# Source row numbers in one table, GpSimd's edge programs written out, and the last roots moved behind the last edge group

**Trace summary.** The page is one execution under the profiler, slowest core; times in us unless marked ns, Lnnn a source line. Parts: engine busy times, 40 slices in busy tenths (PEclk is TensorE's granted clock), DMA queues, the critical chain, the costliest instruction groups (busy, mean ns, idle before and its releaser), DMA issues. The chain is left out here.

```text
span 4284.7 us, 73985 instructions
## 1 busy us (share of the span) xinstructions
PE 3135.3 (73%) x17579; PEld 2557.1 (60%) x17579; DVE 2906.2 (68%) x12639; ACT 2178.4 (51%) x4662; POOL 2780.4 (65%) x2322
## 2 busy tenths in 40 slices
PE   1444444437777687878999998979998677777799
PEld 1433333336666455555666666669997566666698
DVE  3766666658886998966555555556665777777577
ACT  1322222225444787874544444446665354444698
POOL 4777777767777554237777777623334588887443
PEclk9666666657776899999999999989999687788899
DMA  8544444457776887745776767668785233333786
GB/s 306 101 92 91 90 91 90 90 139 203 202 197 166 206 226 199 216 155 123 150 149 149 151 149 152 141 185 245 245 245 177 33 42 43 42 43 39 222 273 231
DMA packets 440713, 652.37 MB, mean 152 GB/s; under 512 B 75786, under 2 KB 229534, under 8 KB 439288
## 3 DMA queue, kind: packets, MB, share of 16 engines
q1 hardware_dynamic: 282344, 468.85, 33.8%
q0 software_dynamic: 156800, 154.58, 25.1%
q10 hardware_dynamic: 1296, 26.16, 1.5%
HBM read 364.71 MB, written 284.62 MB: 152 GB/s over the span
## 5 line engine op out<-in xcount | busy, mean ns | idle before, releaser
L745 POOL DMA_INDIRECT sums<-edges_total,edges_scatter_to x784 | 1260.1, 1607 | 402.7 <-issue 226.5
L155 DVE BATCH_NORM_STATS2 edges_stats<-edges_rows 128x6 f32<-128x128 f32 x980 | 214.9, 280 | 565.7 <-DMA edges_rows<-x,edges_index 272.4
L917 PE MATMUL edges_p_tail<-edges_msg,edges_equal 128*128 128x256 f32 (+1 forms) x1960 | 421.0, 384 | 99.6 <-ACT edges_msg L1910 66.3
L917 PEld LDWEIGHTS edges_p_tail<-edges_msg,edges_equal 128*128 128x128 f32 x1960 | 372.2, 241 | 193.9 <-issue 94.4
L205 ACT ACTIVATE edges_rows<-edges_rows,edges_shift,edges_rstd 128x128 f32<-128x128 f32 x980 | 392.1, 481 | 181.4 <-DVE edges_shift L191 124.2
L729 POOL DMA_INDIRECT edges_rows<-sums,edges_index x392 | 383.1, 977 | 153.2 <-issue 115.2
L729 POOL DMA_INDIRECT edges_rows<-in_x,edges_index x392 | 375.2, 957 | 141.8 <-issue 113.1
L729 POOL DMA_INDIRECT edges_rows<-x,edges_index x392 | 378.2, 965 | 135.2 <-issue 115.8
L2223 POOL DMA_INDIRECT dst_rows_ahead<-sums,dst_index x196 | 185.4, 946 | 322.7 <-SPq L2208 272.3
L1045 PE MATMUL edges_p_turned<-ident,edges_rows 128*128 128x128 f32 x196 | 54.1, 430 | 460.0 <-ACT edges_rows L205 460.0
L1045 PEld LDWEIGHTS edges_p_turned<-ident,edges_rows 128*128 128x128 f32 x196 | 34.7, 215 | 469.3 <-ACT edges_rows L205 378.0
(11 more groups left out here) (303 smaller groups left out, 8427.9 us busy)
## 6 DMA issues: line engine op xcount, KB each, us to landing
sums<-zeros SPq DMA_DIRECT2D x192, 264.0 KB
nodes_t<-sums SPq DMA_DIRECT2D x98, 512.0 KB, 3.7
sums<-late_first_zeros ACTq DMA_DIRECT2D x9, 2838.0 KB, 35.9
sums<-zeros SPq DMA_DIRECT2D x192, 133.0 KB
sums<-zeros SPq DMA_DIRECT2D x192, 132.0 KB
edges_t<-sums SPq DMA_DIRECT2D x98, 258.0 KB, 4.3
nodes_t<-sums SPq DMA_DIRECT2D x98, 258.0 KB, 2.9
edges_t<-sums SPq DMA_DIRECT2D x98, 256.0 KB, 3.1
```

The lines of the kernel that those rows point to most:

```text
L155: ins = dve.bn_stats(stats[:, k, :], x)
L745: pool.indirect_dma_start(table[:, :], bass.IndirectOffsetOnAxis(ap=s.to[:, at, j:j + 1], axis=0), s.total[:, at, j, :], None, compute_op= ...
L917: ins = pe.matmul(to(j), pairs(s.equal[:, b % 2, :], k)[:, j * P:(j + 1) * P], messages(k), start=(k == j), stop=(k == J - 1))
```

**Timings so far.**

| | before |
|---|---|
| median of three runs | 4274.47 us |
| the profiled execution: its time, its span | 4286.7 us, 4284.7 us |
| TensorE busy | 3135.3 us (73%) |
| VectorE (DVE) busy | 2906.2 us (68%), 12639 instructions |
| ScalarE busy | 2178.4 us (51%) |
| GpSimd (POOL) busy | 2780.4 us (65%), 2322 instructions |
| 784 scatter-adds (line 745) | 1260.1 us busy, 1607 ns each |
| 1176 gathers of edge rows (line 729) | 1136.5 us busy |
| mean granted TensorE clock | 0.844 of full speed |

**Task.**

```python
h = jnp.maximum(_layernorm(x, axis=-1), 0.0)
x = x + _L0_gnn_ref(h, ...)   # gathers h[src], h[dst]; segment_sum over src
h = jnp.maximum(_layernorm(x, axis=-1), 0.0)
x = x + _L1_gnn_ref(h, ...)   # gathers h[src]; segment_sum over dst
h = jnp.maximum(_layernorm(x, axis=-1), 0.0)
x = x + _L2_gnn_ref(h, ...)   # gathers h[row], h[col]; segment_sum over row (= src)
h = jnp.maximum(_layernorm(x, axis=-1), 0.0)
x = x + _L3_gnn_ref(h, ...)   # gathers src and dst rows; two sums over src, then the nodes' maps
```

**Change tried.**

`src_index`, a table of the source row numbers of all edges as integers, is made beside `dst_index` in the first stage. Gathers read their row numbers from the two tables; `stage_index`, its tiles and its semaphore go. `pool_edges` is one plain Python loop over all groups, so GpSimd's programs have no loop in them. A gather waits only for the rows' buffer to be free, and only from the fifth group on. `roots_of_stats` in edges3 stands behind VectorE's last edge group. (The arguments `ring` and `extra` are not used by any caller at other than their defaults.)

```diff
+        g.src_index = keep("src_index", [P, ET], I32)
...
-                dve.tensor_scalar(g.dst_index[:, :], g.dst[:, :], float(N - 1), None, ALU.min)
+                for index, key in ((g.src_index, g.src), (g.dst_index, g.dst)):
+                    dve.tensor_scalar(index[:, :], key[:, :], float(N - 1), None, ALU.min)
...
-    def gather(i, b):
-        pool.wait_ge(s.staged, RING * i + b + 1)
-        if beyond(i, b, RING):
+    def gather(grp, lo, hi):
+        if grp >= s.ring and lo == 0:
             for rows_read in used:
-                pool.wait_ge(rows_read, RING * (i - 1) + b + 1)
-        settle()
-        for j in range(J):
-            for (of, _), rows, index in zip(s.gathers, s.rows, s.index):
-                pool.indirect_dma_start(rows[:, b, j, :], None, of[:, :],
-                                        bass.IndirectOffsetOnAxis(ap=index[:, b, j:j + 1], axis=0)
-                                        ).then_inc(s.gathered[b], 16)
+                pool.wait_ge(rows_read, grp - s.ring + 1)
+            settle()
+        for j in range(lo, hi):
+            for (of, index), rows in zip(s.gathers, s.rows):
+                pool.indirect_dma_start(rows[:, grp % s.ring, j, :], None, of[:, :],
+                                        bass.IndirectOffsetOnAxis(ap=index[:, grp * J + j:grp * J + j + 1], axis=0)
+                                        ).then_inc(s.gathered[grp % s.ring], 16)
...
-    if s.totals == RING:
-        pipeline(pool, EDGE_GROUPS, [(0, gather), (4, scatter)])
+    scattered = 0
+    for grp in range(EDGE_GROUPS):
+        gather(grp, 0, J // 2)
+        if grp >= EDGE_GROUPS - extra:
+            scatter(scattered)
+            scattered += 1
+        gather(grp, J // 2, J)
+        if layer == 1:
+            due = scattered < (grp - 2) // 2
+        else:
+            due = grp >= lead
+        if due:
+            scatter(scattered)
+            scattered += 1
+    for grp in range(scattered, EDGE_GROUPS):
+        scatter(grp)
+    if layer != 1:
         pool.wait_ge(s.scattered, 16 * J * EDGE_GROUPS)
...
-def stage_index(dve, s):
...
                 norm_chain, factor_chain = Chain(norm_steps, 2), Chain(factor_steps, NORM_STEPS - 2)
-                roots_of_stats(dve, all_steps, g.stats, g.rstd, g.shift, all_w)
...
                 pipeline(dve, EDGE_GROUPS, [
-                    (0, stage_index(dve, s)), (4, stage_key(dve, s, g.src)), (2, moment),
+                    (4, stage_key(dve, s, g.src)), (2, moment),
                     (4, roots_alone), (4, cosines), (4, known_rows(dve, s, g)), (2, factors),
                     (4, select(dve, s, across, e, exp_ready)), (3, signatures)])
+                roots_of_stats(dve, all_steps, g.stats, g.rstd, g.shift, all_w)
```

More of the change, by code:

```diff
@@ L667, in makers, with edge_space @@
     return sb, sem, ps
-def edge_space(nc, ctx, phase, gathers, width, totals=RING):
+def edge_space(nc, ctx, phase, gathers, width, totals=RING, ring=RING):
     sb, sem, ps = makers(nc, ctx, phase)
@@ L678, in edge_space @@
     q.gathers = gathers
-    q.rows = [sb(f"rows{k}", [P, RING, J, t.shape[1]]) for k, (t, _) in enumerate(gathers)]
-    q.index = [sb(f"index{k}", [P, RING, J], I32) for k, _ in enumerate(gathers)]
+    q.ring = ring
+    q.rows = [sb(f"rows{k}", [P, ring, J, t.shape[1]]) for k, (t, _) in enumerate(gathers)]
     q.key = sb("key", [P, 2, J])
@@ L685, in edge_space @@
     q.equal = sb("equal", [P, 2, BLOCKS])
-    q.staged = sem("indices_staged")
-    q.gathered = [sem(f"gathered{b}") for b in range(RING)]
+    q.gathered = [sem(f"gathered{b}") for b in range(ring)]
     q.scattered = sem("scattered")
@@ L707, in total_free, with row_slot, pool_edges @@
         eng.wait_ge(s.scattered, (16 * J) * (RING * i + b + 1 - s.totals))
-def pool_edges(pool, s, g_, layer, used):
+def row_slot(s, i, b):
+    return b if s.ring == RING else (RING * i + b) % s.ring
+def pool_edges(pool, s, g_, layer, used, lead=4, extra=0):
     table = g_.T[layer]
@@ L719, in settle, with scatter @@
         pool.sem_inc(s.settled, 1)
-    def gather(i, b):
-        pool.wait_ge(s.staged, RING * i + b + 1)
-        if beyond(i, b, RING):
+    def gather(grp, lo, hi):
+        if grp >= s.ring and lo == 0:
             for rows_read in used:
-                pool.wait_ge(rows_read, RING * (i - 1) + b + 1)
-        settle()
-        for j in range(J):
-            for (of, _), rows, index in zip(s.gathers, s.rows, s.index):
-                pool.indirect_dma_start(rows[:, b, j, :], None, of[:, :],
-                                        bass.IndirectOffsetOnAxis(ap=index[:, b, j:j + 1], axis=0)
-                                        ).then_inc(s.gathered[b], 16)
-    def scatter(i, b):
-        grp = RING * i + b
-        if beyond(i, b, 1):
+                pool.wait_ge(rows_read, grp - s.ring + 1)
[5 more added lines that the diff above has]
+                                        ).then_inc(s.gathered[grp % s.ring], 16)
+    def scatter(grp):
+        if grp >= 1:
             pool.wait_ge(s.scattered, grp * (16 * J))
@@ L742, in scatter @@
         settle()
-        at = total_slot(s, i, b)
+        at = grp % s.totals
         for j in range(J):
@@ L746, in scatter @@
                                     s.total[:, at, j, :], None, compute_op=ALU.add).then_inc(s.scattered, 16)
-    if s.totals == RING:
-        pipeline(pool, EDGE_GROUPS, [(0, gather), (4, scatter)])
-        pool.wait_ge(s.scattered, 16 * J * EDGE_GROUPS)
[L751 to L760, removed]
-def stage_index(dve, s):
[L766 to L773, removed]
-def arrived(eng, s, i, b):
-    eng.wait_ge(s.gathered[b], (16 * J * len(s.gathers)) * (i + 1))
+    scattered = 0
[15 more added lines that the diff above has]
+    if layer != 1:
+        pool.wait_ge(s.scattered, 16 * J * EDGE_GROUPS)
+def arrived(eng, s, i, b):
+    each = 16 * J * len(s.gathers)
+    if s.ring == RING:
+        eng.wait_ge(s.gathered[b], each * (i + 1))
+    else:
+        eng.wait_ge(s.gathered[row_slot(s, i, b)], each * ((RING * i + b) // s.ring + 1))
 def stage_key(dve, s, keys, turned=True):
@@ L881, in of_group @@
     def of_group(i, b):
-        if beyond(i, b, RING):
-            dve.wait_ge(s.scattered, (16 * J) * (RING * (i - 1) + b + 1))
-        dve.tensor_scalar(s.to[:, b, :], g_.src_row[:, bass.ds((RING * i + b) * J, J)], 0.0, None,
+        total_free(dve, s, i, b)
+        dve.tensor_scalar(s.to[:, total_slot(s, i, b), :], g_.src_row[:, bass.ds((RING * i + b) * J, J)], 0.0, None,
                           ALU.add).then_inc(s.to_ready, 1)
@@ L945, in edges0 @@
     with ExitStack() as ctx:
-        s = edge_space(nc, ctx, "edges0", [(g.X[0], g.src), (g.X[0], g.dst)], D + 1)
+        s = edge_space(nc, ctx, "edges0", [(g.X[0], g.src_index), (g.X[0], g.dst_index)], D + 1)
         sb, sem = s.sb, s.sem
@@ L1031, in _ @@
                 pipeline(dve, EDGE_GROUPS, [
-                    (0, stage_index(dve, s)), (3, stage_key(dve, s, g.src)), (2, moment), (3, add_scores),
+                    (3, stage_key(dve, s, g.src)), (2, moment), (3, add_scores),
                     (3, first_rows(dve, s, g, across, r, row_chain, keep=g.src_row)), (3, clip),
@@ L1130, in edges1_nodes1 @@
     with ExitStack() as ctx:
-        s = edge_space(nc, ctx, "edges1", [(g.T[0], g.src)], D, TOTALS)
+        s = edge_space(nc, ctx, "edges1", [(g.T[0], g.src_index)], D, TOTALS)
         s.equal_ready = s.to_ready
@@ L1270, in add @@
                                   ALU.add).then_inc(add_ready, 1)
-            in_turn(EDGE_GROUPS, [(0, stage_index(dve, s)), (3, stage_key(dve, s, g.dst)), (4, add), (3, moment),
+            in_turn(EDGE_GROUPS, [(3, stage_key(dve, s, g.dst)), (4, add), (3, moment),
                                   (2, elu)], RING)
@@ L1705, in edges2 @@
     with ExitStack() as ctx:
-        s = edge_space(nc, ctx, "edges2", [(g.X[2], g.src), (g.X[2], g.dst)], 2 * D)
+        s = edge_space(nc, ctx, "edges2", [(g.X[2], g.src_index), (g.X[2], g.dst_index)], 2 * D)
         sb, sem = s.sb, s.sem
@@ L1807, in _ @@
                 pipeline(dve, EDGE_GROUPS, [
-                    (0, stage_index(dve, s)), (3, stage_key(dve, s, g.src, turned=False)), (2, moment),
+                    (3, stage_key(dve, s, g.src, turned=False)), (2, moment),
                     (3, known_rows(dve, s, g)), (3, compare), (3, add_weight), (4, message), (4, nodes_moment)])
@@ L1924, in edges3 @@
     with ExitStack() as ctx:
-        s = edge_space(nc, ctx, "edges3", [(g.X[3], g.src)], D + 1)
+        s = edge_space(nc, ctx, "edges3", [(g.X[3], g.src_index)], D + 1)
         sb, sem = s.sb, s.sem
```

**Forecast.** The prediction took GpSimd's program to set the pace inside an edge stage, with its steady state unchanged. Gains at stage openings summed as 11.2 + 2 = about 13 us, 4274.5 to 4261 us, range 4250 to 4275.

**Effect.** New time over old: 0.9976, so close to no change.

| | before | after |
|---|---|---|
| median, 19 runs each, timed together | 4280.63 us (4271.56 to 4289.75) | 4271.99 us (4259.77 to 4275.63) |
| ratio after to before | | 0.9976, 95% interval 0.9968 to 0.9983 |
| the profiled execution: its time, its span | 4286.7 us, 4284.7 us | 4272.04 us, 4269.9 us |
| VectorE busy, instructions | 2906.2 us, 12639 | 2876.8 us, 12346 |
| GpSimd busy, instructions | 2780.4 us, 2322 | 2784.6 us, 2322 |

The kernel is faster by 0.24%: 8.6 us by the medians, 10.3 us by the ratio (0.0024 x 4280.63; 7.3 to 13.7 us by the interval). The measured 4271.99 us lies in the forecast range of 4250 to 4275 us, 11 us above the forecast time of 4261 us. The before kernel's median over the 19 runs lies 6.2 us above that of the three runs which the forecast started from.

The account below looks back on a forecast made before the run.

Parts of the forecast that it names:

- The opening of the last edge stage: Opening of edges3: the first gather goes at about 3323.5 us, not 3334.74, taking off about 11.2 us.
- The roots should be hidden at the end: End of edges3: the roots, under 11.7 us, fit where VectorE sat idle for 28.18 us, and cost nothing.
- Openings of the second and third edge stages: Openings of edges1 and edges2: first gather no longer waits for a conversion just made, at most 1 us each.
- The first edge stage: edges0: nothing gained, since the first scatter-add waits for data that earlier gathers don't hasten.
- Straight code against a loop: GpSimd's programs in the edge stages: writing them out was doubted to cost time; the stages' body should stay as it is.
- The slower case of the prediction: Edge stages: written-out GpSimd code runs worse than a loop, costing 78 us, less 13, giving 4340 us; slower 0.13.
- the traffic beside it: edges1: its neighbours' traffic, more likely than written-out code, makes twelve instructions take 18.25 us against 17.64.

**Why the prediction was right, and where it was off.**

**Main cause.** The kernel became faster by 8.6 us (4280.63 to 4271.99 us; ratio 0.9976, interval 0.9968 to 0.9983) because the first gather of the last edge stage no longer waits for VectorE to finish the node statistics' roots. VectorE's program had 10.7 us of roots in front of the first row-number conversion, and GpSimd could start nothing before it. Measured from the last wait of the stage before, that gather started after 29.15 us before the change and after 18.10 us with it.

**The opening of the last edge stage: right, within half a microsecond.** The prediction took 11.2 us off it, letting the first gather start 0.4 us behind VectorE's first instruction of the stage and not behind the roots. The traces show 11.05 us at the first gather and 11.6 us at the first scatter-add.

**Which part did it: either one.** The change does two things to this wait, and each opens it by itself. With the roots moved behind the edge groups and nothing else changed, the kernel took 4271.79 us, against 4281.72 us of the kernel before beside it (ratio 0.9979, 0.997 to 0.9987). With the table of row numbers and straight code but the roots left in front it took 4273.63 us (ratio 0.998, 0.9971 to 0.9989). So the two don't add up: with the table there, moving the roots still brings the first scatter-add forward by 3.95 us (63.02 to 59.07 us), the part of the roots that outlasts the transfer of the first rows, and the end of the stage takes most of that back.

**"The roots should be hidden at the end": half wrong.** This is the step of the prediction that missed. VectorE's time was hidden as forecast: its last root ends at about 3955.9 us and it then idles for 19.33 us. But the prediction put the roots' cost at the end at nothing, and GpSimd wasn't left alone by them: a scatter-add beside the first three root instructions took 3.75 us instead of 1.55, and two others 1.69 and 1.89 us. The scatter-adds of the last four groups took 39.8 us, against 36.5 before, 36.2 with the roots in front and 37.3 without any roots. GpSimd's chain of scatter-adds sets the end of the stage (VectorE's first instruction of the next one starts 10.3 us behind it before the change and 10.4 us with it), so about 2.5 us of the 11 came back. In the kernel with only the roots moved the same scatter-adds took 1.77, 1.70 and 1.88 us and the four groups 38.2 us, so less came back there. The difference lies in where a scatter-add starts: there it started 0.34 us before the third root instruction ended, here 2.30 us before.

What nearly always counts is whether a transfer's instruction on GpSimd starts while a VectorE instruction with two SBUF inputs is running. The scatter-add of 1.89 us started 0.46 us before such an instruction ended and is 0.34 us longer than 1.55 us; the one at 3953.41 us started 0.08 us before the end of another and is 0.03 us longer. The one of 1.69 us is an exception: it started beside a root instruction with one input, 0.26 us before that ended, and is 0.14 us longer. In edges1 VectorE has both kinds of instruction side by side in every group, and over the six traces 177 of GpSimd's transfer instructions there started while a 128x512 one with two SBUF inputs had over 0.24 us left. Of these, 173 were lengthened by more than 0.1 us, and the median lengthening was the time left less 0.12 us. Another 310 started while one with an input in PSUM had as much left, and none of them was lengthened.

The Trainium skill, in SBUF — State Buffer, section "SBUF: two separate sides", says that a VectorE instruction with two SBUF inputs and a GpSimd instruction that reads SBUF take one port pair as an exclusive lock, so that the one that starts second waits for the other's end. The traces agree with the wait for the end, at 173 of 177 places. The scatter-add of 3.75 us doesn't fit as well: only 0.76 us of the first root instruction was left when it started, and its 2.20 us more fit the 2.30 us until the third one ended, while a gather that started beside the same first instruction in the kernel with the roots in front was only 0.11 us longer. No run changed where an input lies, so the port itself wasn't isolated.

**Openings of the second and third edge stages: right in sign, a little small.** "At most 1 us each", 2 us in the sum. From the first scatter-add of the last group of edges0 to the first gather of edges1 it took 18.42 us before and 17.74 us now; GpSimd's wait at the opening of edges2 went from 16.00 to 15.58 us. That is 1.1 us instead of 2. In edges1 some of it went again in the turns behind: their mean is 18.20 to 18.23 us in the three kernels with the table and 18.00 to 18.07 us in the three without. Why they lengthen by that much isn't shown.

**The first edge stage: right.** The gather of the fifth group started 6.44 us sooner (69.34 to 62.90 us), and GpSimd then stood 22.97 us instead of 17.21 us before the first scatter-add, which moved by 0.69 us only. The time was given back in the next wait.

**Straight code against a loop: the forecast was right, its reason for edges1 was not.** The slower case of the prediction had 78 us for straight code, drawn from edges1, where twelve instructions took 18.25 us against 17.64 us in the looped edges0. With edges0 written out too, its twelve take 17.65 us, and with straight code alone the kernel's ratio was 1.0003 (0.9994 to 1.0012). What makes edges1 slower isn't the form of GpSimd's code. The prediction put it down to the traffic beside it; the traces show VectorE's instructions instead. The 18.25 us were one turn out of 21, with a mean of 18.05 us. Near the end of that turn, in the kernel before, VectorE and then GpSimd:

```profile
1029.65 0.69 DVE L1217 TENSOR_TENSOR edges_u<-edges_rows,edges_edge_inv 128x512 f32<-128x512 f32 x1
...
1031.19 0.68 DVE L1268 TENSOR_TENSOR edges_added<-edges_x_rows,edges_banks 128x512 f32<-128x512 f32 x1
```

```profile
1029.71 1.44 POOL L729 DMA_INDIRECT edges_rows<-sums,edges_index  x1 [0.30 <-issue]
1031.46 1.63 POOL L745 DMA_INDIRECT sums<-edges_total,edges_scatter_to  x1 [0.31 <-DVE edges_index L770]
```

The gather started inside the first VectorE instruction, whose inputs both lie in SBUF, and took 1.44 us instead of 0.94. The scatter-add started inside the second, one of whose inputs (`edges_banks`) lies in PSUM, and took 1.63 us, as the first of a group does in edges0. In all six traces every transfer instruction of edges1 that was longer by over 0.15 us, 178 of them, started inside a VectorE instruction with two SBUF inputs. In edges0 none of 523 to 525 was longer by that much between 100 and 870 us.

**The size.** 11.05 + 1.1 - 2.5 is 9.7 us. That sum of marks lies inside the measured 7.3 to 13.7 us. The prediction had 13 us, of which 2.5 us is the cost at the end that it left out and 0.9 us the two other openings. It started from a median of three runs, 4274.47 us, that lay 6.2 us under the median of the 19; both together put its likeliest time of 4261 us some 11 us too low, still inside the range of 4250 to 4275. The lower start came from having three runs only: 13 us off the later median is 4267.6 us, nearer to what was measured. The spans of the profiled executions differ by 14.8 us. Part of that isn't the change: the stretch from the first gather of edges1 to that of edges2 varied from 979.6 to 988.1 us among six traces, and with straight code alone, which brought no time, it was 983.1 us.

**What to carry to other kernels.**

At the opening of a stage, ask what the first transfer waits for and what stands ahead of that in its engine's program. Work that nobody needs until later, placed in front of a tiny instruction that the first transfer needs, can cost its whole length (10.7 us of roots, 11.05 us at the gather here); either moving it or making the tiny result beforehand frees the transfer, and doing both gains hardly more than doing one. Work moved into another engine's idle time isn't free if the engine that sets the end writes its transfers at the same moment: look at the length of those instructions after the move, not only at whether the moved work fits, and at whether the moved instructions read both their inputs from SBUF.

**What the runs showed of the hardware.**

- GpSimd's indirect transfers are written out at the same pace from a loop and from straight code: 17.64 us and 17.65 us for eight gathers and four scatter-adds, 0.30 us between two in both.
- A transfer's instruction on GpSimd that starts while VectorE runs an instruction with two SBUF inputs takes longer by about the time that this one has left (median: the time left less 0.12 us; 173 of 177 in edges1). Beside one with an input in PSUM it doesn't (0 of 310).
- A scatter-add's instruction on GpSimd can take 3.75 us instead of 1.55 beside three VectorE instructions of 0.85 us that read a strided 128x392 table. Gathers beside the same three instructions at the opening of edges3, in the kernel with the roots in front, took 1.05 and 1.22 us instead of 0.94.
